# A graph layer: the second node table made behind the first, from a kept intermediate

**Profile.** The page is one execution under the profiler, slowest core; times in us unless marked ns, Lnnn a source line. Parts: engine busy times, 40 slices in busy tenths (PEclk is TensorE's granted clock), DMA queues, the critical chain, the costliest instruction groups (busy, mean ns, idle before and its releaser), DMA issues.

```text
span 1086.4 us, 21392 instructions
## 1 busy us (share of the span) xinstructions
PE 874.7 (81%) x5667; PEld 803.1 (74%) x5667; DVE 893.9 (82%) x3356; ACT 648.9 (60%) x2564; POOL 790.6 (73%) x845
## 2 busy tenths in 40 slices
PE   5995587988888888878888888888888788877764
PEld 3785577887878778777877778878788678767663
DVE  7876578788987998898898899799889789868874
ACT  3883555665765676667576566666666646454441
POOL 7774777777777777777777777777777777777760
PEclk9997667668796886798688688678878866766665
DMA  9984223233332333233333333323333333333320
GB/s 237 287 240 126 71 71 84 83 80 89 81 95 77 95 84 91 76 98 87 86 83 88 82 93 88 83 77 98 87 85 90 84 84 89 89 83 82 83 73 21
DMA packets 85545, 105.36 MB, mean 97 GB/s; under 512 B 27044, under 2 KB 67640, under 8 KB 85416
## 3 DMA queue, kind: packets, MB, share of 16 engines
q0 software_dynamic: 27616, 58.71, 20.5%
q1 hardware_dynamic: 56696, 45.01, 14.5%
q10 hardware_dynamic: 1104, 0.18, 0.1%
HBM read 90.95 MB, written 12.88 MB: 96 GB/s over the span
## 4 chain that ended last, share of the span: by engine, by line
POOL 54%; issue 20%; DVE 13%; PE 8%; DMA 3%; DVEq 1%; ACT 1%; SPq 0%; POOLq 0%; ACTq 0%
POOL gath L474 54%; DVE z L609 4%; PE agg_ps L1202 2%; DMA gath<-p_table,src_all 2%; DVE z L595 2%; PE pre_ps L1229 2%; PE agg_ps L912 1%; PE oht_ps L1214 1%; PE agg_ps L1235 1%; DVE nt L566 1%; DVE nt L564 1%; DVE onehot L491 1%; DVE z L544 1%; DVE nt L562 1%; DVEq L498 1%
## 5 line engine op out<-in xcount | busy, mean ns | idle before, releaser
L474 POOL DMA_INDIRECT gath<-p_table,src_all x767 | 725.6, 946 | 244.0 <-issue 230.6
L912 PE MATMUL agg_ps<-onehot,gel 128*128 128x80 f32 x1664 | 256.2, 311 | 89.8 <-ACT gel L780 85.1
L912 PEld LDWEIGHTS agg_ps<-onehot,gel 128*128 128x128 f32 x1664 | 237.0, 222 | 115.9 <-issue 70.2
L762 ACT ACTIVATE gel<-z 128x128 f32<-128x128 f32 x832 | 244.9, 299 | 81.1 <-DVE z L544 64.6
L780 ACT ACTIVATE gel<-z 128x512 f32<-128x512 f32 x208 | 129.1, 628 | 240.8 <-DVE z L595 240.2
L905 PE MATMUL pre_ps<-win_q,edge_t 128*128 128x128 f32 x1664 | 256.9, 323 | 13.2 <-ACT edge_t L747 7.9
L905 PEld LDWEIGHTS pre_ps<-win_q,edge_t 128*128 128x128 f32 x1664 | 249.4, 238 | 16.2 <-ACT edge_t L747 11.9
L609 DVE SCALAR_TENSOR_TENSOR z<-z,nt,agg_ps 128x128 f32<-128x128 f32 x832 | 254.9, 340 | 1.9
L544 DVE TENSOR_TENSOR z<-pre_ps,gath 128x512 f32<-128x512 f32 x192 | 125.5, 682 | 115.5 <-DMA gath<-p_table,src_all 112.6
L762 ACT ACTIVATION_READ_ACCUMULATOR gel<-z 128x1 f32 x832 | 158.4, 190 | 0.0
L893 PE MATMUL oht_ps<-ident_bf,onehot 128*80 128x128 bf16 x832 | 99.5, 291 | 68.1 <-DVE onehot L491 67.9
(11 more groups left out here) (122 smaller groups left out, 944.1 us busy)
## 6 DMA issues: line engine op xcount, KB each, us to landing
edge_t<-in_rbf_t SPq DMA_DIRECT2D x104, 128.0 KB
gath<-p_table,src_all POOLq DMA_INDIRECT x767
x_u<-in_x SPq DMA_DIRECT2D x51, 121.0 KB
out<-out_u SPq DMA_DIRECT2D x51, 121.0 KB
x_s<-in_x SPq DMA_DIRECT2D x12, 512.0 KB, 5.9
win_q<-q_table SPq DMA_DIRECT2D x104, 40.0 KB
p_table<-gel SPq DMA_DIRECT2D x12, 256.0 KB, 4.5
q_table<-gel SPq DMA_DIRECT2D x12, 256.0 KB, 5.5
```

The source lines that it names most:

```text
L474: pool.indirect_dma_start(out=gath[:, par, h, t, :], out_offset=None, in_=p_table, in_offset=bass.IndirectOffsetOnAxis(ap=(src_all[:, g * ...
L762: ins = nc.scalar.activation(gel[:, h, t, :], z[:, par, h, t, :], ACT.Square, accum_out=ssum[:, par, 2 * h * GT + t:2 * h * GT + t + 1])
L912: return nc.tensor.matmul(win_ps[:, h, 0:WIN], gel[:, h, t, :], onehot[:, slot, t, :], start=start, stop=(t == GT - 1), skip_group_check=True)
```

**Timings so far.**

- time, median of 3 (lowest, highest): 1086.01 us (1085.74, 1086.38)
- the profiled execution's time; its span: 1088.28 us; 1086.4 us
- busy: PE, DVE, ACT, POOL: 874.7 us (81%), 893.9 us (82%), 648.9 us (60%), 790.6 us (73%)
- gathers of P, line 474 (GpSimd): 767, mean 946 ns
- gathers of x, line 1519 (GpSimd): 64, mean 951 ns
- granted TensorE clock, whole span: 0.774
- window 22 to 87 us (node stage): PE, DVE, ACT busy: 64.20, 48.27, 54.20 us of 65.00; clock 1.00; DMA share 0.88
- window 137 to 257 us (edge stage): PE, DVE, POOL busy: 103.16, 93.23, 90.73 us of 120.00; clock 0.69
- window 257 to 500 us: PE, DVE, POOL busy: 203.92, 219.52, 183.84 us of 243.00; clock 0.81

**Computes.**

```python
edge_attr = rbf @ rtm_w.T + rtm_b
xf = layernorm(h @ ntm_w.T + ntm_b, norm_g, norm_b)      # h = relu(layernorm(x))
i, j = (edge_index[0], edge_index[1])
cat = concatenate((xf[i], xf[j], edge_attr), axis=-1)
h = layernorm(cat @ l1_w.T + l1_b, ln_g, ln_b)
m = gelu(h, approximate=False) @ l2_w.T + l2_b
agg = segment_sum(m, j, num_segments=x.shape[0])
return x + agg @ mtn_w.T
```

**Patch.** Only P is made in the pipelined steps. y (the centred projection) is kept for all chunks in `acc`, the tile that later holds the sums, and the scales are kept in `r_all`. Behind the last step a loop over the chunks makes Q from y into two PSUM slots, ScalarE scales nine chunks and DVE four, and each is stored. DVE clears each piece of `acc` in the same loop (before, all of it ahead of the node stage). In the steps, P of tiles 0 and 1 is scaled by ScalarE, P of tiles 2 and 3 by DVE (before: P by ScalarE, Q by DVE). The constant terms of Q are no longer added to its rows: rows 80 to 95 of the window operand hold a sixteenth of them each, and the matching rows of the edge operand are ones. The first root is taken ahead of the early weights, and the late weights are made behind the last P step. `acc_u`, used only when results are redone, moves into `x_v`.

```diff
@@ buffers
-        q_bias = sb("q_bias", [P, FEAT])
-        rs = sb("rs", [P, 2, 6, 2 * CT])
+        rs = sb("rs", [P, 2, 5, 2 * CT])
+        r_all = sb("r_all", [P, STEPS, 2 * CT])
-        acc_u = sb("acc_u", [P, 2, UNIT])
+        acc_u = x_v[:, 0, 0:2 * UNIT].rearrange("p (s n) -> p s n", s=2)
-        pq_s = gel[:, :, :, :].rearrange("p s t f -> p s (t f)").rearrange("p s (c f) -> p s c f", c=CT)
+        p_s = gel[:, :, 0:CT, :]
+        q_s = x_s[:, :, :].rearrange("p t h -> p (t h)").rearrange("p (s t f) -> p s t f", s=Q_SLOTS, t=CT)
@@ TensorE, node stage
-                if is_step(k, LAG_PQ):
-                    pe.wait_ge(w_done, N_WEIGHTS)
                 if chunk_of(k, LAG_PQ):
                     c, tiles, rows = chunk_of(k, LAG_PQ)
                     pe.wait_ge(yc_ready, 2 * c + 2)
                     pe.wait_ge(p_scaled, c + 1)
-                    pe.wait_ge(q_scaled, c + 1)
+                    pe.wait_ge(p_high_scaled, c + 1)
                     for t in range(tiles):
-                        for part in range(2):
-                            nc.tensor.matmul(pq_ps[0:rows, slot, part, t, :], yc_s[:, slot, t * P:t * P + rows],
-                                             ab_t[:, part * FEAT:(part + 1) * FEAT], start=True, stop=True)
+                        nc.tensor.matmul(pq_ps[0:rows, slot, t // 2, t, :], yc_of(c, t, rows), ab_t[:, 0:FEAT],
+                                         start=True, stop=True)
...
             over_steps(pe, step)
+            late_weights()
+            pe.wait_ge(p_high_scaled, FULL_CHUNKS + 2)
+            for c in range(CHUNKS):
+                tiles, rows = chunk_size(c)
+                if c >= 2:
+                    wait_q_scaled(pe, c - 2)
+                for t in range(tiles):
+                    ins = nc.tensor.matmul(pq_ps[0:rows, c % 2, 1, t, :], yc_of(c, t, rows), ab_t[:, FEAT:2 * FEAT],
+                                           start=True, stop=True)
+                ins.then_inc(q_ready, 1)
@@ ScalarE, node stage
-                    for t in range(tiles):
-                        ins = nc.scalar.activation(pq_s[0:rows, 1 - slot, t, 0:FEAT],
-                                                   pq_ps[0:rows, 1 - slot, 0, t, :], ACT.Copy,
-                                                   scale=rs[0:rows, 1 - slot, 4, CT + t:CT + t + 1])
+                    for t in range(min(tiles, CT // 2)):
+                        ins = nc.scalar.activation(p_s[0:rows, 1 - slot, t, :], pq_ps[0:rows, 1 - slot, 0, t, :],
+                                                   ACT.Copy, scale=r_all[0:rows, c + LAG_PQ, CT + t:CT + t + 1])
                     ins.then_inc(p_scaled, 1)
...
+            for c in range(CHUNKS):
+                if c in Q_ON_DVE:
+                    continue
+                tiles, rows = chunk_size(c)
+                act.wait_ge(q_ready, c + 1)
+                if c >= Q_SLOTS:
+                    act.wait_ge(q_out[c % Q_SLOTS], 16)
+                for t in range(tiles):
+                    ins = nc.scalar.activation(q_s[0:rows, c % Q_SLOTS, t, :], pq_ps[0:rows, c % 2, 1, t, :], ACT.Copy,
+                                               scale=r_all[0:rows, c + LAG_PQ, CT + t:CT + t + 1])
+                ins.then_inc(q_by_act, 1)
@@ DVE, node stage
+                if is_step(k, 1):
+                    early_weights()
                 if chunk_of(k, LAG_SCALE):
                     c, tiles, rows = chunk_of(k, LAG_SCALE)
-                    dve.wait_ge(q_out[1 - slot], slot_loaded(c, 1 - slot))
-                    for t in range(tiles):
-                        ins = nc.vector.scalar_tensor_tensor(
-                            pq_s[0:rows, 1 - slot, t, FEAT:2 * FEAT], pq_ps[0:rows, 1 - slot, 1, t, :],
-                            rs[0:rows, 1 - slot, 4, CT + t:CT + t + 1], q_bias[0:rows, :], ALU.mult, ALU.add)
-                    ins.then_inc(q_scaled, 1)
+                    dve.wait_ge(p_out[1 - slot], slot_loaded(c, 1 - slot))
+                    if tiles == CT:
+                        for t in range(CT // 2, CT):
+                            ins = nc.vector.tensor_scalar(
+                                p_s[0:rows, 1 - slot, t, :], pq_ps[0:rows, 1 - slot, 1, t, :],
+                                r_all[0:rows, c + LAG_PQ, CT + t:CT + t + 1], None, ALU.mult)
+                        ins.then_inc(p_high_scaled, 1)
                 if chunk_of(k, LAG_STATS):
                     c, tiles, rows = chunk_of(k, LAG_STATS)
...
-                if is_step(k, 0):
-                    early_weights()
-                if is_step(k, 2):
-                    late_weights()
...
             relative()
+            late_weights()
+            for c in range(CHUNKS):
+                tiles, rows = chunk_size(c)
+                dve.wait_ge(q_ready, c + 1)
+                if c in Q_ON_DVE:
+                    if c >= Q_SLOTS:
+                        dve.wait_ge(q_out[c % Q_SLOTS], 16)
+                    for t in range(tiles):
+                        ins = nc.vector.tensor_scalar(q_s[0:rows, c % Q_SLOTS, t, :], pq_ps[0:rows, c % 2, 1, t, :],
+                                                      r_all[0:rows, c + LAG_PQ, CT + t:CT + t + 1], None, ALU.mult)
+                    ins.then_inc(q_by_dve, 1)
+                nc.vector.memset(acc[:, c * CHUNK:min((c + 1) * CHUNK, TABLE_ROWS)], 0.0).then_inc(acc_zero, 1)
             dve.wait_ge(idx_mm, 2)
@@ SyncE
+                for c in range(X_RING, CHUNKS):
+                    load_x(c)
+                    if c >= X_RING + 3:
+                        store_p(c - X_RING - 3)
+                for c in range(CHUNKS - X_RING - 3, CHUNKS):
+                    store_p(c)
+                for c in range(CHUNKS):
+                    wait_q_scaled(sp, c)
+                    store(q_table, q_s[:, c % Q_SLOTS, :, :], c, q_out[c % Q_SLOTS])
+                sp.wait_ge(acc_zero, CHUNKS)
...
+                for slot in range(Q_SLOTS):
+                    sp.wait_ge(q_out[slot], 16 * len(range(slot, CHUNKS, Q_SLOTS)))
@@ constants and weights
-                then_const(nc.gpsimd.memset(edge_t[:, :, :], 0.0))
+                then_const(nc.gpsimd.memset(edge_t[:, :, :], 1.0))
...
-                    copied(nc.vector.tensor_copy(q_bias[:, :], bias_ps))
-
-                nc.vector.memset(acc[:, :], 0.0).then_inc(acc_zero, 1)
+                    for s in range(2):
+                        copied(nc.vector.tensor_scalar(win_q[64:RBF_ROW, s, :], bias_ps[64:RBF_ROW, :],
+                                                       1.0 / (RBF_ROW - WIN), None, ALU.mult))
```

More of the change, by code:

```diff
@@ L47 @@
 X_RING = 4
+Q_ON_DVE = (5, 7, 9, 11)
+Q_SLOTS = 2 * X_RING
 LAG_STATS, LAG_RELU, LAG_TRANSPOSE, LAG_Y, LAG_PQ, LAG_SCALE = range(6)
@@ L92 @@
 N_CONSTS = 4
-EARLY_WEIGHTS, N_WEIGHTS = 9, 12
+EARLY_WEIGHTS, N_WEIGHTS = 9, 13
 N_IDX = 8
@@ L188, in bass_gnn_layer @@
         ht_s = z[:, 1, :, :, :].rearrange("p s t f -> p s (t f)").rearrange("p s (k n) -> p s k n", k=2)
-        yc_s = gath[:, 1, 0, :, :].rearrange("p t f -> p (t f)").rearrange("p (s n) -> p s n", s=2)
         ysq_s = gath[:, 1, 1, :, :].rearrange("p t f -> p (t f)").rearrange("p (s n) -> p s n", s=2)
@@ L207, in bass_gnn_layer @@
         l1_ps = pre_ps[:, 0, 0:3 * FEAT]
-        ml_ps = pre_ps[:, 1, 0:HID + FEAT]
-        bias_ps, wr_ps = pre_ps[:, 1, 512:512 + FEAT], pre_ps[:, 1, 512 + FEAT:512 + 2 * FEAT]
-        base_ps, miss_ps = oht_ps[:, 0:GROUPS], oht_ps[0:1, 512:514]
+        ml_ps = oht_ps[:, 512:512 + HID + FEAT]
+        bias_ps, wr_ps = agg_ps[:, 0, 0:FEAT], agg_ps[:, 0, FEAT:2 * FEAT]
+        base_ps, miss_ps = oht_ps[:, 0:GROUPS], agg_ps[0:1, 1, 510:512]
         w_in = sem("w_in")
@@ L244, in bass_gnn_layer @@
         p_scaled = sem("p_scaled")
-        q_scaled = sem("q_scaled")
+        p_high_scaled = sem("p_high_scaled")
+        q_ready = sem("q_ready")
+        q_by_act = sem("q_by_act")
+        q_by_dve = sem("q_by_dve")
         p_out = [sem("p_out0"), sem("p_out1")]
-        q_out = [sem("q_out0"), sem("q_out1")]
+        q_out = [sem(f"q_out{s}") for s in range(Q_SLOTS)]
         s_ready = sem("s_ready")
@@ L1148, in stored, with wait_q_scaled, chunk_size @@
             return slot_loaded(c, slot) + 16
+        def wait_q_scaled(eng, c):
+            if c in Q_ON_DVE:
+                eng.wait_ge(q_by_dve, Q_ON_DVE.index(c) + 1)
+            else:
+                eng.wait_ge(q_by_act, sum(n not in Q_ON_DVE for n in range(c + 1)))
+        def chunk_size(c):
+            return (CT, P) if c < FULL_CHUNKS else (1, LAST_ROWS)
         def over_steps(eng, step):
@@ L1177, in reused, with yc_of, nodes_tensor @@
             return not isinstance(c, int) or c >= 2
-        def nodes_tensor(pe):
+        def yc_of(c, t, rows):
+            return acc[:, c * CHUNK + t * P:c * CHUNK + t * P + rows]
+        def nodes_tensor(pe, late_weights):
             def window_starts():
@@ L1259, in relu @@
```

(73 more changed lines are left out.)

**Estimate beforehand.** GpSimd's issue of 767 gathers was taken as the bound, so time follows the first gather. Steps (6.6 us) and late weights (about 1 us) land P some 7.5 us earlier: 1078.5 us predicted, between 1075 and 1083.

**After the run.** New time over old: 0.9927, so faster.

The changed kernel took 1078.37 us (median of 4, 1077.40 to 1079.78), the kernel before 1085.90 us (median of 4, 1085.74 to 1086.38) beside it. The ratio is 0.9927, with a 95% interval of 0.9915 to 0.9940: 7.5 us faster. The two profiled executions lie 9.1 us apart (1088.28 and 1079.20 us), because the one of the kernel before took 1.9 us more than the slowest of its four timed runs; so a difference read from the two traces can miss that of the medians by about 2 us.

What follows compares the result with a forecast made beforehand.

Steps and rivals of the forecast that it cites:

- The step: Node stage: the loop of DVE and ScalarE was expected to set a step of about 4.85 us, down from 5.44.
- about 0.95 us of products: Node-stage step: TensorE loses half of its P and Q products, about 0.95 us of 1.95.
- DVE's 0.26 us of waiting for TensorE: Node-stage step before the change: DVE waits only 0.26 us for TensorE, so DVE and ScalarE were called nearly full.
- 0.55 us: Node-stage step: DVE and ScalarE each scale two tiles instead of four, saving some 0.55 us.
- 6.6 us for the steps: Node stage: shorter steps were to give 6.6 us over 12 steps.
- Early and late weights: Node stage: late weights out of DVE's way give about 1 us; the first root ahead of the weights gives little.
- the second chunk's statistics: Early node stage: the next chunk's statistics start no sooner, so taking the first root early gives little.
- The first gather: GpSimd: P lands some 7.5 us earlier, so its first gather of P starts near 88 us instead of 95.51.
- The Q stage behind P: Before the edge stage: computing starts some 18 us later relative to gathers; four groups (40 us) of buffer hide most.
- the 10.3 us that could be won: GpSimd before its first gather of P: idle 10.34 us, so at most about 10.3 us can be won.

**Why the prediction was right, and where its terms were off.**

**The main cause.** The kernel is bound by GpSimd's issue of 767 gathers, and the change lets the first one start 7.3 us sooner (95.51 to 88.22 us), because the steps of the node stage became shorter (4.67 instead of 5.38 us on average in seven steady ones). That the end hangs on this instant was shown by holding the gathers back until Q was stored, with computing nearly where it was (DVE's first use of gathered data at 111.70 instead of 112.66 us): the first gather moved by 16.5 us, to 104.76, and the time by 17.3 us, to 1095.72 us. From the first gather to the last GpSimd took 958.2 us before and 956.7 after, and the time after the last gather hardly changed (32.7 us before, 32.5 after). A gather instruction lasts 0.94 us, while its data land about 2.5 us after its start, as the chain of waits of the changed kernel shows (start, duration from issue to landing):

```profile
966.21 2.59 DMA gath<-p_table,src_all
986.19 2.47 DMA gath<-p_table,src_all
```

So what is counted here is GpSimd's own work and not the transfer. The Trainium skill, "Perfetto Trace Analysis", section "DMA Instruction — SWDGE (GPSIMD)", says the same: the profiler ends such an instruction when its descriptors have been generated, not when the data have moved; by that rule, the trace agrees.

**The step: forecast 4.85 us, measured 4.67 us.** The forecast said that TensorE would lose about 0.95 us of products, but that the loop of DVE and ScalarE, relieved by half of its scaling, would set the new step. In the changed kernel TensorE waits for DVE's copy by at most 0.3 us in steady steps and DVE no longer waits for TensorE, so the loop of DVE is the nearer limit, by little. With the Q products made in the step as well, it was 5.27 us and the time 1084.38 us; with four tiles scaled per engine it was 5.10 us and the time 0.9950 of the kernel before, 5.2 us faster. Neither relief gives the whole gain alone, and that of TensorE is the larger part: without it the step stays at 5.27 us, which is TensorE's own loop, and in the kernel before TensorE was busy in all 20.00 us from 40 to 60. So TensorE, not DVE and ScalarE, set the step of that kernel. What was mis-sized is the saving: I took DVE's 0.26 us of waiting for TensorE as if it stayed in the loop (5.44 less 0.55 is 4.89), but it vanished, and I read a single step of 5.44 us where seven average 5.38. The forecast's 6.6 us for the steps are 12 times the 0.55 us; by its own step of 4.85 us they would have been 7.1.

**What took that back: a wait for x, not forecast.** Two steps early in the stage lasted 6.28 and 6.41 us instead of 4.67 in the profiled execution. The timeline of the changed kernel, DVE, then TensorE:

```profile
28.63 1.41 DVE L1396 BATCH_NORM_STATS2 bn<-x_s 128x6 f32<-128x256 f32 x4 [2.14 <-DMA x_s<-in_x]
...
28.31 0.95 PE L1250 MATMUL agg_ps<-ones,gath 128*128 128x1 f32 x8
31.42 2.92 PE L1221 MATMUL agg_ps<-z,ntm_t 128*128 128x512 f32 x4 [2.16 <-DVE z L1415]
34.13 1.83 PE L1233 MATMUL oht_ps<-ident,z 128*128 128x128 f32 x8
```

and the windows of the same stretch (from:to, length, PE busy, count, granted clock, DMA share, GB/s):

```profile
29.00:31.00 2.00, 0.26 (x3) 1.00 1.05 344
31.00:32.00 1.00, 0.58 (x2) 1.00 0.60 205
32.00:33.00 1.00, 1.00 (x3) 0.67 0.44 137
33.00:34.00 1.00, 1.00 (x2) 0.50 1.21 156
34.00:35.00 1.00, 1.00 (x6) 0.50 0.07 15
35.00:36.00 1.00, 1.00 (x7) 0.62 0.93 328
36.00:37.00 1.00, 1.00 (x12) 1.00 1.14 391
```

From 22 to 30 us the DMA engines are full (share 1.12; 1.10 before), and this chunk, the first that is loaded into a used buffer, comes no sooner than before: its statistics start at 28.63 us, against 28.45. DVE waited 2.14 us for it, against 0.65 us before. What holds it back is likely the issue of loads on SyncE; this is read from the timeline of SyncE, of the kernel before, then of the changed one (start, duration of the issue), and no run tested it:

```profile
9.19 13.27 SPq L1456 DMA_DIRECT2D q_table<-acc  x1
```

```profile
16.26 6.32 SPq L1477 DMA_DIRECT2D x_s<-in_x  x1
```

Before, a small store ahead of this load took until 22.46 us to be issued; after, the load itself begins to be issued at 16.26 us but is through only at 22.58. If so, a node stage that is quicker up to here only waits longer. TensorE stood idle for 2.16 us behind DVE's wait, started again at 31.42 us at full clock, and from about 32.3 to 35.6 us was granted 0.50, which is the 1.2 GHz level: the four products of y took 2.92 us instead of 1.98, the eight transposes 1.83 instead of 1.04. In another trace with the same node stage, with waits of 1.32 and 1.34 us and the clock at 1.00, the same two steps lasted 5.46 and 4.73 us: the longer wait and the fall of the clock cost 2.5 us. The Trainium skill, "TensorE: Matmul & The Clock Gate", section "HAM oscillation — how this bites in real kernels", describes such a pattern: TensorE waits for a DMA, and the work behind the wait runs at the half clock. The trace agrees in this, and differs in size: the waits described there are 3 to 5 us long, the one here was 2.16 us, and the clock fell only when TensorE had been at work again for about 1 us. Up to the root after the second of these steps the changed kernel had lost 1.6 us against the one before (20.00 to 38.18 instead of 20.74 to 37.28); the steady steps and the end of the stage then gave 7.9 us. So a step shorter than forecast and two steps longer than forecast offset each other, and the term of 6.6 us for the steps came out at 6.25 us (from the third root to the last store of P, 70.71 to 64.46 us). That the sum fell on the measured time to 0.1 us is luck of this kind, and luck once more in that the profiled pair lies 9.1 us apart and the medians 7.5.

**Early and late weights: forecast 1 us, measured 0.7 us, mostly from something else.** The third root comes at 20.00 instead of 20.74 us. Taking the late weights away from DVE (from 19.41 to 20.74 us in the trace before) gave only about 0.2 us of this, as DVE then waited 1.01 us for ScalarE ahead of that root. The rest came from earlier. The forecast said that the second chunk's statistics would start no sooner; they do, at 12.77 instead of 13.40 us, because the clearing of the sums, 5.39 us on DVE that ended at 7.5 us, no longer delays the first ones (7.09 instead of 7.69); that term was missed, and 0.5 us of it was left at the third chunk's statistics (16.21 instead of 16.72). The landing of the last block of P gave the remaining 0.3 us (3.29 to 2.99). The first gather was forecast near 88 us and started at 88.22.

**The Q stage behind P is hidden: right.** Edge computing was forecast to start from about 107 us instead of 97 and some 18 us later relative to the gathers. DVE's first use of gathered data came 24.4 us after the first gather instead of 8.0, so 16.4 us later. GpSimd was not held up. With more clears on DVE that held computing back by another 9.7 us against the first gather the time was 1077.98 us; by 20.6 us, GpSimd stopped once for 7.34 us and the time was 1084.77 us. So the buffer of four groups still had some 13 us to spare behind the Q stage (20.6 less 7.3).

**What to carry to other kernels.**

Where one engine issues without a gap from its first item to its last, the time is its start plus its work: move ahead of the start only what that start needs, and put the rest behind it, as far as the buffer between the engines reaches. Before relieving the engine that looks busiest in a pipelined step, take the next engine's loop from the same rows; here one relief alone gave 0.1 or 0.3 us of a step and both 0.7. And a step made shorter needs its input sooner: look at the loads of the first chunks, where DMA is fullest, and at when each is issued.

**What the runs showed of the hardware that was not expected.**

- The same node stage ended at different instants. In three more traces whose node stage is that of the changed kernel (the gathers held back, and computing held back twice) the last store of P was issued at 84.38, 82.15 and 82.74 us, against 84.46. In the late two, TensorE's clock fell after the wait for x (0.83 from 30 to 40 us; TensorE had stood idle for 2.16 and 2.12 us); in the early two it stayed at 1.00 (1.34 and 1.66 us). In the one at 82.15 DVE waited 1.32 us for x. In that trace P was there when the gathers of x ended, and the first gather of P began at 85.77 with a gap of 0.32 us: 9.7 of the 10.3 us that could be won were won in it. Its execution took 1078.87 us all the same, against 1079.20, as its gathers took 1.6 us more in all (see the next point). The four timed runs of the changed kernel spread over 2.4 us and the ten with computing held back by 20.6 us over 4.1, while the ten with the Q products in the step, whose clock stayed at 1.00 in the trace, spread over 1.0 and the first four of the kernel before over 0.6 (19 later ones, with a single one at 1087.84, over 2.0). That the clock is the cause of the spread was only argued, as timed runs have no trace.
- The mean gather of P took 944 ns in three of the seven traces (724.0 to 724.1 us of GpSimd) and 946 ns in the other four (725.6 to 725.8 us). 1.5 us of the 9.0 us between the two profiled spans came from this. The experiments fell on both sides, two and three, without relation to what they changed; the cause stays open.
